# A per-tile softmax, a later Gelu table load and three reordered pieces of work in an eight-core image block kernel

## The chip, the cores and the metric

The kernel runs on all 8 cores of one Trainium2 chip, one image of 128 channels and 16 x 16 pixels on each. Every core runs the same program on its own image. The metric is the device time of the slowest core in microseconds (us).

## What is computed

Four residual layers stand one behind the other: attention, a first mixture of experts, a channel attention, and a second mixture of experts. Cut to the part that the change touches and its reader:

```python
x = x + _L0_conv_ref(_ln_c(x), ...)       # attention; inside it:
    sim  = einsum('bhid,bhjd->bhij', qh, kh)     # 256 pixels, 16 sampled positions, 8 heads
    attn = softmax(sim, axis=-1)                 # over the 16 positions
    out  = einsum('bhij,bhjd->bhid', attn, vh)   # then w_out, + b_out
t = t + _L0_ffn_ref(_ln_t(t), ...)        # 8 experts, every one run on all 256 pixels:
    h = gelu(x @ w1[e].T + b1[e]); y = h @ w2[e].T + b2[e]; out += comb[:, e] * y
x = x + _L1_conv_ref(_ln_c(x), ...)       # channel attention
t = t + _L1_ffn_ref(_ln_t(t), ...)        # a second layer of 8 experts
```

## The kernel before, in words

The program is written engine by engine, by hand: each engine has one list of instructions, run in the order in which they are written, and semaphores tie the lists together. There is no scheduler. The 256 pixels are two tiles of 128 (`TT = 2`).

**Attention, to the normalised tokens.** TensorE computes the scores of both tiles into one PSUM bank, `pC` (L387), and signals once, behind the second. VectorE takes the maximum of both tiles in one reduction (`mx`, L791), subtracts it tile by tile (L796, `cent_done`), sums the exponentials tile by tile (`sm`, L800), takes one reciprocal for both (`rs`, L802) and multiplies tile by tile (L804, `att_done`). ScalarE computes the exponentials in place (L626), loads the table for Gelu by a call of Gelu on one column (`load_table`, L580), and copies the first transposed tile (`attT`, L629). TensorE transposes both tiles (L401); VectorE copies the second (L806); TensorE multiplies each by `vo`, which completes the tokens `x1t` (L406). VectorE splits the gate weights in two parts (`gate_parts`, L809 and L810), then takes statistics of the two tiles of `x1t` (L733 and L735, `var_done`). GpSimd raises the variance to the power -1/2 (`rstd`, L984, `root_done`). VectorE normalises tile 0 (L742), ScalarE tile 1 (L586); TensorE transposes them (L344), ScalarE copies the result as `xh` (L649), VectorE makes the rest `xl` (L838), and the experts begin.

**Experts.** Each matrix product is made of three float32r products: high part times high part (`wh`, `xh`), and the two cross products with the low parts (`wl`, `xl`). The layer runs as 17 units, each hidden product (L445 to L447) followed four units later by its output product (L504 to L508). ScalarE applies Gelu, ScalarE or VectorE rounds (`hh`), VectorE makes the rest (`hl`), VectorE weighs the outputs (`prod`) and GpSimd adds them up (`acc`).

**Weights.** 16 experts' weights come in as `raw`, in a ring of 6 places, issued from the SyncE queue; from the seventh on (index 6) each load waits until both `wl` pieces of the expert six before are made (L317). A weight piece is half an expert. Pieces 0 to 9 of `wh` are rounded by ScalarE (L592), and those of later experts are cast by 11 DMAs issued from GpSimd (L979). `wl` pieces are made by VectorE (pieces 0, 1, 2, 4, 5; L726) and by GpSimd (the others; L974). The tables `HI_PIECES`, `LO_PIECES`, `POOL_CASTS` and `POOL_LO` say how many pieces stand at each place of a list.

**Filler.** `keep_clock` (L338) runs matmuls of 512 columns on zeros, `KEEP` says how many at each place; their result is never read.

Of the kernel before, what the change touches and what calls it, by code (L numbers as in the profile page):

```python
# [68 lines left out]
LO_ORDER = dict(dve=LO_DVE, pool=LO_POOL)  # L69


HI_PIECES = dict(dist=2, samples=2, x1t=3, xh=1, gelu=(0, 0, 1, 1))
LO_PIECES = dict(samples=1, kv=1, sim=1, norm1=1, resid=1)
POOL_CASTS = dict(softmax=2, norm1=9)
POOL_LO = dict(softmax=1, acc=1, norm2=2, chexp=1, norm3=2)
POOL_LO_WINDOW = ((3, 2, 2, 2, 2, 0), (3, 2, 2, 2, 0, 0))

KEEP = dict(start=12, offsets=7, samples=4, kv=1, softmax=7, norm=7, input=2, outer=4, first=1, q=1)
LEAD = 4
TAIL_AT = 11  # L80

# [23 lines left out]
def metaformer(nc, x, xt, params, weights_in, out):  # L105
    ctx = ExitStack()
    with ctx:
# [9 lines left out]
        def flat(a):  # L117
            return a.rearrange("p a b -> p (a b)")
# [146 lines left out]
        def tile(a, t):  # L265
            return a[:, t * P:(t + 1) * P]
# [65 lines left out]
        def _(pe):  # L332
            mm, transpose = nc.tensor.matmul, nc.tensor.transpose

            def keep_clock(n):

                for _ in range(n):
                    mm(pH[1][:], idle[:].to_broadcast([P, P]), idle[:].to_broadcast([P, 4 * P]), start=True, stop=True)  # L338
# [8 lines left out]
            def attention():  # L347
                pe.wait_ge(idle_ready, 1)
                keep_clock(KEEP["start"])
                pe.wait_ge(first_in, 16)  # L350
                turned(pH[0], 0).then_inc(xn0_mm, 1)
                keep_clock(KEEP["first"])

                pe.wait_ge(xn_s_done, 1)
                mm(pB[:, 0:POS], col("wq"), xn_s[:], start=True, stop=True).then_inc(q_s_mm, 1)
                keep_clock(KEEP["q"])
                pe.wait_ge(xn_c_done, 1)
                mm(pC[:, 0:PIX], col("wq"), xn_c[:], start=True, stop=True).then_inc(q_mm, 1)

                pe.wait_ge(tm_done, 1)  # L360
                mm(pA[:, 0:2 * GP], ones[:].to_broadcast([P, P]), tm[:].rearrange("p a g s -> p (a g s)"),  # L361
                   start=True, stop=True).then_inc(off_mm, 1)
                for t in range(TT):
                    last = mm(tile(pY[0], t), tile(xn_c, t), col("wq"), start=True, stop=True)
                last.then_inc(qT_mm, 1)

                keep_clock(KEEP["offsets"])

                pe.wait_ge(qT_done, 1)
                pe.wait_ge(smp_done, 1)  # L370
                for t in range(TT):
                    last = mm(pH[2][:, 0:GP], tile(qT, t), smp[:, t], start=t == 0, stop=t == TT - 1)  # L372
                last.then_inc(kvf_mm, 1)
                keep_clock(KEEP["samples"])

                pe.wait_ge(th_done, 1)
                pe.wait_ge(par_in, 16)
                pe.wait_ge(kvf_done, 1)
                mm(pA[:, 0:POS], col("wk"), kvf[:], start=True, stop=True)
                mm(pA[:, POS:2 * POS], col("wv"), kvf[:], start=True, stop=True).then_inc(kv_mm, 1)  # L380

                keep_clock(KEEP["kv"])

                pe.wait_ge(q_sb, 1)
                pe.wait_ge(kbd_done, 1)
                for t in range(TT):
                    last = mm(tile(pC, t), tile(q, t), flat(kbd[:]), start=True, stop=True)  # L387
                last.then_inc(sim_mm, 1)

                pe.wait_ge(vbd_done, 1)  # L390
                mm(pY[0][:, 0:P], flat(vbd[:]), col("wo"), start=True, stop=True).then_inc(vo_mm, 1)

                pe.wait_ge(xb_done, 1)
                for t in range(TT):
                    mm(x1t[t], tile(xb, t), ident, start=True, stop=False)
                keep_clock(KEEP["softmax"])

                heads = att[:].rearrange("p (t g) s -> p t (g s)", t=TT)
                for t in range(TT):
                    pe.wait_ge(att_done, t + 1)  # L400
                    transpose((pA, pH[0])[t][:, 0:P], heads[:, t], ident).then_inc(attT_mm, 1)  # L401

                pe.wait_ge(vo_sb, 1)
                for t in range(TT):
                    pe.wait_ge((attT0_sb, attT1_sb)[t], 1)
                    mm(x1t[t], tile(attT, t), vo[:], start=False, stop=True).then_inc(x1t_mm, 1)  # L406

                pe.wait_ge(cent_done, TT)
                mm(pC[:, 0:PIX], vo[:], attT[:], start=True, stop=True).then_inc(x1c_mm, 1)
                keep_clock(KEEP["norm"])  # L410
# [162 lines left out]
        def _(act):  # L573
# [20 lines left out]
            def attention():  # L594
                normalise(0)

                act.wait_ge(xn0_mm, 1)
                fn(xn_s[:].rearrange("p (u v) -> p u v", u=GRID), sampled(pH[0][:, 0:PIX]), ACT.Copy)\
                    .then_inc(xn_s_done, 1)
                fn(xn_c[:], pH[0][:, 0:PIX], ACT.Copy).then_inc(xn_c_done, 1)  # L600

                act.wait_ge(first_in, 16)
                act.wait_ge(q_s_mm, 1)
                fn(tg[:], pB[:, 0:POS], ACT.Gelu, bias=col("b_off1"), scale=col("w_off1")).then_inc(tg_done, 1)
                act.wait_ge(q_mm, 1)
                fn(q[:], pC[:, 0:PIX], ACT.Copy).then_inc(q_sb, 1)
                act.wait_ge(off_mm, 1)
                fn(flat(th[:]), pA[:, 0:2 * GP], ACT.Tanh).then_inc(th_done, 1)

                act.wait_ge(th_done, 1)  # L610
                rows = [a.rearrange("p (g u v) -> p g u v", u=GRID, v=GRID) for a in (dist[:, 0], th[:, 0])]
                for u in range(GRID):
                    last = fn(rows[0][:, :, u], rows[1][:, :, u], ACT.Abs, bias=col("far_y")[:, u:u + 1],
                              scale=OFFSET_SCALE * PIX_SCALE)
                last.then_inc(dist_done, 1)
                act.wait_ge(qT_mm, 1)
                fn(qT[:], pY[0][:, 0:PIX], ACT.Copy).then_inc(qT_done, 1)
                weights_hi(HI_PIECES["dist"])
                load_table(ACT.Exp)
                weights_hi(HI_PIECES["samples"])  # L620
                act.wait_ge(vo_mm, 1)
                fn(vo[:], pY[0][:, 0:P], ACT.Copy).then_inc(vo_sb, 1)
                for t in range(TT):
                    act.wait_ge(cent_done, t + 1)
                    part = att[:, t * HEADS:(t + 1) * HEADS]
                    fn(part, part, ACT.Exp).then_inc(exp_done, 1)  # L626
                load_table(ACT.Gelu)
                act.wait_ge(attT_mm, 1)
                fn(tile(attT, 0), pA[:, 0:P], ACT.Copy).then_inc(attT0_sb, 1)  # L629
                weights_hi(HI_PIECES["x1t"])  # L630
                normalise(1)

# [76 lines left out]
        def _(dve):  # L709
# [34 lines left out]
            def attention():  # L744
# [41 lines left out]
                tt(vbd[:], spread(pA[:, POS:2 * POS], 1, HEADS), spread(group, 2, POS), ALU.mult).then_inc(vbd_done, 1)  # L786

                weights_lo(LO_PIECES["sim"])
                dve.wait_ge(sim_mm, 1)
                scores = pC[:, 0:TT * GP].rearrange("p (g s) -> p g s", s=POS)  # L790
                link(red(mx[:], scores, AX, ALU.max))  # L791

                def heads(a, t):
                    return a[:, t * HEADS:(t + 1) * HEADS]
                for t in range(TT):
                    tt(heads(att, t), heads(scores, t), spread(heads(mx, t), 2, POS), ALU.subtract)\  # L796
                        .then_inc(cent_done, 1)
                for t in range(TT):
                    dve.wait_ge(exp_done, t + 1)
                    last = red(heads(sm, t), heads(att, t), AX, ALU.add)  # L800
                link(last)
                link(nc.vector.reciprocal(rs[:], sm[:]))  # L802
                for t in range(TT):
                    tt(heads(att, t), heads(att, t), spread(heads(rs, t), 2, POS), ALU.mult).then_inc(att_done, 1)  # L804
                dve.wait_ge(attT_mm, 2)
                nc.vector.tensor_copy(tile(attT, 1), pH[0][:, 0:P]).then_inc(attT1_sb, 1)  # L806
                dve.wait_ge(par_in, 16)
                gates = par[:, COL["gate0"][0]:COL["gate1"][1]].rearrange("p (l e) -> p l e", l=2)
                link(nc.vector.tensor_copy(gate_parts[:, :, 0], gates))  # L809
                tt(gate_parts[:, :, 1], gates, gate_parts[:, :, 0].bitcast(F32), ALU.subtract).then_inc(dve_const, 1)  # L810

                statistics(1, x1t)
                normalise(1, x1t)
                weights_lo(LO_PIECES["norm1"])

            def channels():
# [146 lines left out]
        def _(pool):  # L963
# [43 lines left out]
            pool.wait_ge(smp_done, 1)  # L1007
            tt(xb[:], x_c[:], col("b_out").to_broadcast([P, PIX]), ALU.add).then_inc(xb_done, 1)
            pool.wait_ge(cent_done, 1)
            weights_lo(POOL_LO["softmax"])  # L1010
            weights_hi(POOL_CASTS["softmax"])
            root(1)
            weights_hi(POOL_CASTS["norm1"])
            experts(0)
# [69 lines left out]
```

## Time and profile before

| | |
|---|---|
| median of 3 runs | 86.74 us (86.54 to 87.0) |
| the profiled execution, its own time | 86.62 us |
| its span on the slowest core (core 5) | 84.8 us |
| spans of the eight cores | 84.1 to 84.8 us |
| busy share of the span: TensorE, VectorE, ScalarE, GpSimd | 91, 71, 70, 63 % |

The span is the time from the first to the last instruction of one core; the execution's own time is 1.82 us longer than that of the slowest core. Times in the views of the trace are us from the start of that span. An engine's row in the timeline gives start, duration, engine, line, operation, what is written and read, how many instructions the row merges, and in brackets how long the engine had been idle before it and what ended that.

### The profile page before, as it was taken

The numbers are of one execution on the slowest core, as the hardware profiler recorded it, in microseconds if no ns is written. First come the engines' busy times: TensorE is split into PE (matmuls) and PEld (weight loads), VectorE is DVE, ScalarE is ACT, GpSimd is POOL, SyncE is SP. The second block draws the span as 40 slices with busy tenths as digits, with TensorE's granted clock in tenths as the row PEclk, the third lists the DMA queues.
The fourth block names the chain that finished last, engine by engine and source line by source line (L and its number), as shares of the span: only waits on it lengthen the run. The fifth ranks groups of instructions, "written<-read, shape, count | busy, mean of one in ns | idle before, by whom it ended". The sixth has DMA issues, their size and how long they took to land.

```text
span 84.8 us, 1677 instructions; the slowest of 8 cores (84.1 to 84.8 us)
## 1 busy us (share of the span) xinstructions
PE 77.3 (91%) x544; PEld 63.4 (75%) x544; DVE 60.3 (71%) x173; ACT 59.0 (70%) x139; POOL 53.4 (63%) x61
## 2 busy tenths in 40 slices
PE   5998988989999999999999979789999999999940
PEld 2333636454899999999999634529999999999930
DVE  1252488877887735669998736538798997999880
ACT  4215697793799999999899123734987995886700
POOL 1030050658978989999968098595019999998300
PEclk9999999999999999999999999999999999999999
DMA  1369999998999999999999782430000174000001
GB/s 27 108 174 216 309 309 336 305 276 288 263 288 301 290 332 307 315 365 354 313 346 267 259 340 87 99 149 8 0 0 4 36 184 163 0 0 0 0 0 62
DMA packets 4920, 15.86 MB, mean 187 GB/s; under 512 B 552, under 2 KB 1200, under 8 KB 4912
## 3 DMA queue, kind: packets, MB, share of 16 engines
q1 hardware_dynamic: 3040, 9.58, 37.1%
q0 software_dynamic: 1584, 5.77, 23.7%
q10 hardware_dynamic: 288, 0.41, 1.8%
q8 instruction: 4, 0.07, 0.3%
q14 instruction: 4, 0.03, 0.2%
HBM read 15.62 MB, written 0.14 MB: 186 GB/s over the span
## 4 chain that ended last, share of the span: by engine, by line
PE 43%; POOL 26%; issue 18%; DVE 8%; ACT 1%; POOLq 0%; DVEq 0%; ACTq 0%
POOL wl L974 14%; PE pH L338 8%; POOL wh L979 7%; PE pY L508 5%; PE pY L504 4%; PE pY L505 4%; PE pH L445 4%; PE pH L446 4%; PE pH L447 4%; POOL rstd L984 3%; POOL acc L999 2%; DVE xn L742 1%; PE pA L361 1%; PE pH L387 1%; PE pH L372 1%
## 5 line engine op out<-in xcount | busy, mean ns | idle before, releaser
L974 POOL TENSOR_TENSOR wl<-raw,wh 128x512 fp32r<-128x512 f32 x27 | 34.2, 1288 | 9.7 <-DVE comb L898 4.8
L664 ACT ACTIVATE pH<-pH,par 128x256 f32<-128x256 f32 x60 | 24.1, 450 | 3.8 <-PE pH L447 2.1
L910 DVE TENSOR_TENSOR hl<-pH,hh 128x512 fp32r<-128x512 f32 x30 | 20.4, 689 | 5.2 <-ACT hh L673 4.8
L338 PE MATMUL pH<-idle 128*128 128x512 bf16 x62 | 18.3, 432 | 0.9 <-DVE idle L953 0.9
L504 PE MATMUL pY<-hh,wh 128*128 128x256 f32 x64 | 18.3, 287 | 0.0
L508 PE MATMUL pY<-hl,wh 128*128 128x256 f32 x64 | 18.1, 283 | 0.0
L505 PE MATMUL pY<-hh,wl 128*128 128x256 f32 x64 | 17.8, 279 | 0.0
L445 PE MATMUL pH<-xh,wh 128*128 128x256 f32 x56 | 16.0, 286 | 0.0
L446 PE MATMUL pH<-xh,wl 128*128 128x256 f32 x56 | 15.8, 283 | 0.0
L447 PE MATMUL pH<-xl,wh 128*128 128x256 f32 x56 | 15.8, 282 | 0.0
L673 ACT ACTIVATE hh<-pH 128x512 fp32r<-128x512 f32 x19 | 11.4, 600 | 1.6
L338 PEld LDWEIGHTS pH<-idle 128*128 128x128 bf16 x62 | 6.8, 113 | 7.4 <-issue 2.8
L505 PEld LDWEIGHTS pY<-hh,wl 128*128 128x128 f32 x64 | 12.1, 190 | 0.0
L504 PEld LDWEIGHTS pY<-hh,wh 128*128 128x128 f32 x64 | 12.1, 189 | 0.0
L508 PEld LDWEIGHTS pY<-hl,wh 128*128 128x128 f32 x64 | 12.0, 187 | 0.0
L447 PEld LDWEIGHTS pH<-xl,wh 128*128 128x128 f32 x56 | 10.7, 190 | 0.0
L446 PEld LDWEIGHTS pH<-xh,wl 128*128 128x128 f32 x56 | 10.7, 190 | 0.0
L445 PEld LDWEIGHTS pH<-xh,wh 128*128 128x128 f32 x56 | 10.6, 189 | 0.0
L999 POOL TENSOR_TENSOR acc<-acc,prod 128x256 f32<-128x256 f32 x10 | 7.4, 737 | 1.8 <-DVE prod L924 1.6
L908 DVE CAST hh<-pH 128x512 fp32r<-128x512 f32 x11 | 7.5, 683 | 0.8 <-ACT pH L664 0.7
L984 POOL TENSOR_TENSOR rstd<-mv,half 128x2 f32<-128x2 f32 x4 | 2.9, 716 | 8.1 <-DVE mv L735 8.1
L924 DVE SCALAR_TENSOR_TENSOR prod<-pY,par,cb 128x256 f32<-128x256 f32 x15 | 7.2, 477 | 0.7 <-issue 0.6
(212 smaller groups left out, 112.1 us busy)
## 6 DMA issues: line engine op xcount, KB each, us to landing
raw<-in_weights SPq DMA_DIRECT2D x16, 512.0 KB, 8.7
wh<-in_weights POOLq DMA_DIRECT2D x11, 512.0 KB, 15.4
cb<-comb_rows SPq DMA_DIRECT2D x2, 384.0 KB, 5.2
par<-in_params ACTq DMA_DIRECT2D x1, 249.5 KB, 6.7
par<-in_params ACTq DMA_DIRECT2D x1, 152.0 KB, 3.0
xt_in<-in_xt SPq DMA_DIRECT2D x1, 128.0 KB, 2.8
x_c<-in_x SPq DMA_DIRECT2D x1, 128.0 KB, 6.6
out<-x_moe SPq DMA_DIRECT2D x1, 128.0 KB, 1.8
```

The source lines that it names most:

```text
L338: mm(pH[1][:], idle[:].to_broadcast([P, P]), idle[:].to_broadcast([P, 4 * P]), start=True, stop=True)
L445: mm(bank, hi, mh, start=first, stop=False)
L446: mm(bank, lo, mh, start=False, stop=False)
L447: return mm(bank, hi, ml, start=False, stop=last)
L504: mm(y, hi, ring(hh, K)[:, part], start=j == 0, stop=False)
L505: mm(y, lo, ring(hh, K)[:, part], start=False, stop=False)
L508: last = mm(y, hi, ring(hl, K)[:, part], start=False, stop=j == J - 1)
L664: last = fn(one, one, ACT.Gelu, bias=col(f"b1_{n}")[:, t:t + 1])
L673: fn(ring(hh, K), unit_bank(u), ACT.Copy).then_inc(hi_act, 1)
L910: tt(ring(hl, K), unit, ring(hh, K).bitcast(F32), ALU.subtract).then_inc(lo_done, 1)
L974: tt(w_rows(wl, i), raw_rows(i), w_rows(wh, i).bitcast(F32), ALU.subtract).then_inc(w_lo["pool"], 1)
L999: tt(acc[:], (resid[n] if e == 0 else acc)[:], prod[:, e % 2], ALU.add).then_inc(acc_done, 1)
```

## The change

Five things are done. (1) The softmax goes tile by tile: the scores of tile 1 go to the bank `pY[1]`, each tile has its own signal, and VectorE has a maximum, a reciprocal and a multiplication for each tile. (2) ScalarE loads the Gelu table behind the copy of `attT`, not ahead of it. (3) One `wh` piece of ScalarE moves from ahead of tile 1's normalisation to behind the copy of `xh`. (4) VectorE makes the gate parts behind the normalisation of tile 0, not ahead of the statistics. (5) GpSimd issues its first two casting DMAs first, and makes its `wl` piece behind the second `att_done`. Of the filler, 7 matmuls ahead of both transpositions become 4 ahead of the first and 2 ahead of the second.

```diff
-HI_PIECES = dict(dist=2, samples=2, x1t=3, xh=1, gelu=(0, 0, 1, 1))
+HI_PIECES = dict(dist=2, samples=2, x1t=2, xh=2, gelu=(0, 0, 1, 1))
-KEEP = dict(... softmax=7, ...)
+KEEP = dict(... softmax=(4, 2), ...)
@@ TensorE
                 for t in range(TT):
-                    last = mm(tile(pC, t), tile(q, t), flat(kbd[:]), start=True, stop=True)
-                last.then_inc(sim_mm, 1)
+                    mm((pC, pY[1])[t][:, 0:GP], tile(q, t), flat(kbd[:]), start=True, stop=True).then_inc(sim_mm, 1)
...
-                keep_clock(KEEP["softmax"])
                 heads = att[:].rearrange("p (t g) s -> p t (g s)", t=TT)
                 for t in range(TT):
+                    keep_clock(KEEP["softmax"][t])
                     pe.wait_ge(att_done, t + 1)
                     transpose((pA, pH[0])[t][:, 0:P], heads[:, t], ident).then_inc(attT_mm, 1)
@@ ScalarE
-                load_table(ACT.Gelu)
                 act.wait_ge(attT_mm, 1)
                 fn(tile(attT, 0), pA[:, 0:P], ACT.Copy).then_inc(attT0_sb, 1)
+                load_table(ACT.Gelu)
                 weights_hi(HI_PIECES["x1t"])
                 normalise(1)
@@ VectorE
                 weights_lo(LO_PIECES["sim"])
-                dve.wait_ge(sim_mm, 1)
-                scores = pC[:, 0:TT * GP].rearrange("p (g s) -> p g s", s=POS)
-                link(red(mx[:], scores, AX, ALU.max))
...
                 for t in range(TT):
-                    tt(heads(att, t), heads(scores, t), spread(heads(mx, t), 2, POS), ALU.subtract)\
+                    dve.wait_ge(sim_mm, t + 1)
+                    scores = (pC, pY[1])[t][:, 0:GP].rearrange("p (g s) -> p g s", s=POS)
+                    link(red(heads(mx, t), scores, AX, ALU.max))
+                    tt(heads(att, t), scores, spread(heads(mx, t), 2, POS), ALU.subtract)\
                         .then_inc(cent_done, 1)
                 for t in range(TT):
                     dve.wait_ge(exp_done, t + 1)
-                    last = red(heads(sm, t), heads(att, t), AX, ALU.add)
-                link(last)
-                link(nc.vector.reciprocal(rs[:], sm[:]))
-                for t in range(TT):
+                    link(red(heads(sm, t), heads(att, t), AX, ALU.add))
+                    link(nc.vector.reciprocal(heads(rs, t), heads(sm, t)))
                     tt(heads(att, t), heads(att, t), spread(heads(rs, t), 2, POS), ALU.mult).then_inc(att_done, 1)
                 dve.wait_ge(attT_mm, 2)
                 nc.vector.tensor_copy(tile(attT, 1), pH[0][:, 0:P]).then_inc(attT1_sb, 1)
+
+                statistics(1, x1t)
+                normalise(1, x1t)
                 dve.wait_ge(par_in, 16)
                 gates = par[:, COL["gate0"][0]:COL["gate1"][1]].rearrange("p (l e) -> p l e", l=2)
                 link(nc.vector.tensor_copy(gate_parts[:, :, 0], gates))
                 tt(gate_parts[:, :, 1], gates, gate_parts[:, :, 0].bitcast(F32), ALU.subtract).then_inc(dve_const, 1)
-
-                statistics(1, x1t)
-                normalise(1, x1t)
                 weights_lo(LO_PIECES["norm1"])
@@ GpSimd
             pool.wait_ge(cent_done, 1)
+            weights_hi(POOL_CASTS["softmax"])
+            pool.wait_ge(att_done, TT)
             weights_lo(POOL_LO["softmax"])
-            weights_hi(POOL_CASTS["softmax"])
             root(1)
```

`link(ins)` makes VectorE wait for the end of `ins` before its next instruction.

VectorE's list from the last piece of `wl` in the attention to the first of the statistics, before (`mx` the maxima, `sm` the sums, `rs` the reciprocals):

```order
L726 TENSOR_TENSOR wl<-raw,wh 128x512
L791 TENSOR_REDUCE mx<-pH 128x16
L796 TENSOR_TENSOR att<-pH,mx 128x128 x2
L800 TENSOR_REDUCE sm<-att 128x8 x2
L802 RECIPROCAL rs<-sm 128x16
L804 TENSOR_TENSOR att<-att,rs 128x128 x2
L806 COPY attT<-pH 128x128
L809 CAST gate_parts<-par 128x2x8
L810 TENSOR_TENSOR gate_parts<-par,gate_parts 128x2x8
L733 BN_STATS bns<-pB 128x6
```

The same place in the changed kernel:

```order
L724 TENSOR_TENSOR wl<-raw,wh 128x512
L793 TENSOR_REDUCE mx<-pH 128x8
L794 TENSOR_TENSOR att<-pH,mx 128x128
L793 TENSOR_REDUCE mx<-pY 128x8
L794 TENSOR_TENSOR att<-pY,mx 128x128
L798 TENSOR_REDUCE sm<-att 128x8
L799 RECIPROCAL rs<-sm 128x8
L800 TENSOR_TENSOR att<-att,rs 128x128
L798 TENSOR_REDUCE sm<-att 128x8
L799 RECIPROCAL rs<-sm 128x8
L800 TENSOR_TENSOR att<-att,rs 128x128
L802 COPY attT<-pH 128x128
```

The maximum and the reciprocal stand twice, on half the columns, and tile 0's multiplication stands ahead of tile 1's sum; the statistics follow the copy directly.

ScalarE's list from the exponentials to the first Gelu of the experts, before:

```order
L626 ACTIVATE att<-att 128x128 x2
L580 ACT_TABLE_LOAD
L580 ACTIVATE table_load<-half 128x1
L629 ACTIVATE attT<-pA 128x128
L592 ACTIVATE wh<-raw 128x512 x3
L586 ACTIVATE xn<-xn,rstd 128x128
L649 ACTIVATE xh<-pA 128x256
L592 ACTIVATE wh<-raw 128x512
```

And in the changed kernel:

```order
L624 ACTIVATE att<-att 128x128 x2
L626 ACTIVATE attT<-pA 128x128
L578 ACT_TABLE_LOAD
L578 ACTIVATE table_load<-half 128x1
L590 ACTIVATE wh<-raw 128x512 x2
L584 ACTIVATE xn<-xn,rstd 128x128
L647 ACTIVATE xh<-pA 128x256
L590 ACTIVATE wh<-raw 128x512 x2
```

The table load and its one-column call now stand behind the copy of `attT`, and one of three `wh` pieces has gone behind `xh`.

## Rows read from the trace of the kernel before

**Rows 1.** Windows: length, busy of PE, PEld, DVE, ACT, POOL, clock, DMA, GB/s

```profile
14.00:21.50 7.50, 6.91 (x36) 3.88 (x36) 5.70 (x20) 5.15 (x13) 4.53 (x7) 1.00 0.97 293
22.70:46.80 24.10, 24.10 (x204) 23.92 (x203) 18.47 (x45) 23.12 (x54) 21.63 (x23) 1.00 1.08 314
```

**Rows 2.** Timeline of VectorE, 14 to 21.6 us

```profile
14.04 0.68 DVE L726 TENSOR_TENSOR wl<-raw,wh 128x512 fp32r<-128x512 f32 x1
14.79 0.42 DVE L791 TENSOR_REDUCE mx<-pH 128x16 f32<-128x256 f32 x1
15.25 0.49 DVE L796 TENSOR_TENSOR att<-pH,mx 128x128 f32<-128x128 f32 x2
15.92 0.48 DVE L800 TENSOR_REDUCE sm<-att 128x8 f32<-128x128 f32 x2 [0.18 <-ACT att L626]
16.44 0.25 DVE L802 RECIPROCAL rs<-sm 128x16 f32<-128x16 f32 x1
16.73 0.51 DVE L804 TENSOR_TENSOR att<-att,rs 128x128 f32<-128x128 f32 x2
17.65 0.29 DVE L806 COPY attT<-pH 128x128 f32<-128x128 f32 x1 [0.42 <-PE pH L401]
17.86 0.22 DVE L809 CAST gate_parts<-par 128x16 fp32r<-128x16 f32 x1
...
18.41 0.30 DVE L733 BATCH_NORM_STATS2 bns<-pB 128x6 f32<-128x128 f32 x1
...
18.85 0.26 DVE L733 BATCH_NORM_STATS2 bns<-pH 128x6 f32<-128x128 f32 x1
...
21.53 0.42 DVE L838 TENSOR_TENSOR xl<-pA,xh 128x256 fp32r<-128x256 f32 x1 [0.35 <-ACT xh L649]
```

**Rows 3.** Timeline of VectorE cut at 15.45 us: the first L796 alone

```profile
15.25 0.29 DVE L796 TENSOR_TENSOR att<-pH,mx 128x128 f32<-128x128 f32 x1
```

**Rows 4.** Timeline of TensorE, 14 to 18.4 us

```profile
14.07 0.68 PE L387 MATMUL pH<-kbd,q 128*128 128x128 f32 x4 [0.25 <-DVE kbd L785]
...
15.26 1.69 PE L338 MATMUL pH<-idle 128*128 128x512 bf16 x7
17.09 0.33 PE L401 MATMUL pA<-par,att 128*128 128x128 f32 x1
...
17.91 0.46 PE L406 MATMUL pB<-vo,attT 128*128 128x128 f32 x2 [0.29 <-ACT attT L629]
```

**Rows 5.** Timeline of ScalarE, 15.5 to 23.4 us

```profile
15.57 0.51 ACT L626 ACTIVATE att<-att 128x128 f32<-128x128 f32 x2 [0.28 <-DVE att L796]
16.10 1.28 ACT L580 ACT_TABLE_LOAD   x1
...
17.50 0.26 ACT L629 ACTIVATE attT<-pA 128x128 f32<-128x128 f32 x1
17.66 1.66 ACT L592 ACTIVATE wh<-raw 128x512 fp32r<-128x512 f32 x3
20.23 0.40 ACT L586 ACTIVATE xn<-xn,rstd 128x128 f32<-128x128 f32 x1 [0.92 <-POOL rstd L984]
...
22.57 0.81 ACT L664 ACTIVATE pH<-pH,par 128x256 f32<-128x256 f32 x2 [0.56 <-PE pH L482]
```

**Rows 6.** Timeline of GpSimd, 15.6 to 39.6 us

```profile
15.62 1.26 POOL L974 TENSOR_TENSOR wl<-raw,wh 128x512 fp32r<-128x512 f32 x1 [3.06 <-DVE att L796]
16.82 1.25 POOL L979 DMA_DIRECT2D wh<-in_weights  x2
19.43 0.71 POOL L984 TENSOR_TENSOR rstd<-mv,half 128x2 f32<-128x2 f32 x1 [1.35 <-DVE mv L735]
...
37.07 2.54 POOL L974 TENSOR_TENSOR wl<-raw,wh 128x512 fp32r<-128x512 f32 x2
```

**Rows 7.** DMA issues of the page: count, size of one, us from issue to landing

```profile
raw<-in_weights SPq DMA_DIRECT2D x16, 512.0 KB, 8.7
```

**Rows 8.** Timeline of TensorE at the start of the program

```profile
0.94 5.30 PE L338 MATMUL pH<-idle 128*128 128x512 bf16 x12 [0.94 <-DVE idle L953]
```

More of the change, by code:

```diff
@@ L76 @@
 POOL_LO_WINDOW = ((3, 2, 2, 2, 2, 0), (3, 2, 2, 2, 0, 0))
-KEEP = dict(start=12, offsets=7, samples=4, kv=1, softmax=7, norm=7, input=2, outer=4, first=1, q=1)
+KEEP = dict(start=12, offsets=7, samples=4, kv=1, softmax=(4, 2), norm=7, input=2, outer=4, first=1, q=1)
 LEAD = 4
```

## The prediction

> **What bounds the kernel now.** I read the windows first. From 22.70 to 46.80 us, the first layer of experts, TensorE is busy for 24.10 us of 24.10 at a granted clock of 1.00 [rows 1]. Whatever happens in there on other engines is cover, and this stretch can only begin earlier or later. What the change edits lies ahead of it, from 14 to 21.5 us. There TensorE is busy 6.91 of 7.50 us, but much of that is filler [rows 1, 4], so the stretch is set by a relay between engines. The timelines show the relay, one engine at a time. On VectorE [rows 2] it is maxima 14.79, differences 15.25, sums 15.92, reciprocal 16.44, multiplications 16.73 to 17.24. Then comes TensorE's transposition, 17.09 and 0.33 long [rows 4], then two copies, ScalarE's for tile 0 from 17.50 to 17.76 [rows 5] and VectorE's for tile 1 from 17.65 to 17.94 [rows 2]. TensorE starts x1t of tile 0 at 17.91, 0.15 us behind ScalarE's copy, and ends it at 18.37 [rows 4]. The statistics start at 18.41 for tile 0 and 18.85 for tile 1 [rows 2], GpSimd's rstd at 19.43 [rows 6], ScalarE's half of the normalisation at 20.23 [rows 5], and xl at 21.53 [rows 2]. So the question is by how much the second tile's statistics (18.85) move, since from there to the experts nothing is changed but work laid beside the relay.
>
> About what a measurement of this kernel can tell from no change is 0.5%, 0.43 us.
>
> **Term 1, the softmax by tiles.** First what pipelining gives: one difference of 128 columns takes 0.29 us alone [rows 3] and two take 0.49 [rows 2], so an independent instruction starts 0.20 behind the one before, and a linked one 0.04 behind its end (14.79 + 0.42 = 15.21 against 15.25 [rows 2]). A reduction of 128 columns is 0.29 by the same reading of the sums (0.48 for two), and the maximum of 256 columns is 0.42 [rows 2], so a split maximum costs 0.29 twice. For the reciprocal, 0.25 at 16 columns [rows 2], I take 0.21 at 8. Its bounds are half of it (0.13) and all of it.
>
> The start: the wl piece begins at 14.04, its successor could follow 0.61 behind it (the piece takes 0.68 and the next unlinked one overlaps its last 0.07), but now waits until the scores of both tiles are there at 14.75 [rows 2, 4]. With a signal for tile 0 alone, the first maximum starts at 14.65, 0.14 earlier. Then: maximum 14.65 to 14.94, difference of tile 0 14.98 to 15.26, maximum of tile 1 from 15.18 to 15.47, its difference 15.51 to 15.80. ScalarE's exponential takes 0.30 (two in 0.51 [rows 5]) and begins 0.03 behind a difference, so tile 0 is ready by 15.59. Its sum starts 0.20 behind tile 1's difference, 15.71 to 15.99, reciprocal 16.03 to 16.24, multiplication 16.28 to 16.57. Before it ended near 17.02, so **tile 0 gains 0.45**. Tile 1: sum 16.48 to 16.76, reciprocal 16.80 to 17.01, multiplication 17.05 to 17.33, against 17.24 before, so **tile 1 loses 0.09**.
>
> **Term 2, from att to the statistics.** Tile 0 is transposed from 16.62 to 16.95, and ScalarE, which now has no table load ahead of it, copies it from 16.98 to 17.24. Before, the load ran from 16.10 to 17.38 with its one-column call behind it, and the copy started at 17.50 although its input was there at 17.42 [rows 4, 5]. So the load cost 0.08 there, and if it had stayed in place it would now end at about 17.2 and cost 0.35 on tile 0. Tile 0's product waits in TensorE's list behind the second transposition (17.39) and ends at about 18.0, so its statistics start at 18.02. Tile 1 is what ends last: transposed 17.39 to 17.72, copied 17.75 to 18.04, product from 18.19 (the 0.15 of tile 0) to 18.65 (its 0.46 [rows 4]), statistics at 18.69. That is 0.16 ahead of 18.85. The four statistics instructions are no longer one run behind tile 0's product (0.44 from the first to the third [rows 2]); only the last pair stands behind tile 1. **Sum so far: 0.16 us earlier.** Bounds: without any overlap on VectorE tile 1's multiplication would end at 17.86, and the statistics would be 0.4 later than now; the other end is tile 1's product arriving as tile 0's pair ends (18.46), 0.39 earlier.
>
> **Term 3, what is laid beside the relay.** ScalarE: copy until 17.24, load and one-column call until the next instruction starts, 1.40 (16.10 to 17.50 [rows 5]), so 18.66, then two wh pieces. Three take 1.66 and each further one 0.52 [rows 5], so 1.14, ending at 19.80. Its half of the normalisation is due at 20.23 - 0.16 = 20.07, so 0.27 is left and the price is nothing. With three pieces it would have been 0.25 late. The piece put behind xh costs 0.52, and ScalarE had 0.56 idle there ahead of the first Gelu [rows 5], so nothing, at most 0.05. VectorE: the two gate instructions now stand between xn and a wl piece. They cost at most 0.55 (17.86 to the statistics at 18.41) and about 0.34 by their own lengths, against 0.35 of idle ahead of xl [rows 2]. That is nothing, at most 0.2 on xl alone, which TensorE reads only behind four other products. GpSimd: casts from 15.33 for 1.25, then it waits for the second att_done at 17.33, wl piece until 18.66, rstd due at 19.27: 0.6 left [rows 6], nothing. Queued behind that wl piece is SyncE's load of expert 7's weights (index from 0), which is issued about 1.8 later, at 18.7. It lands 8.7 behind that [rows 7], about 27.4, and GpSimd's pieces of that expert begin at 37.07 [rows 6]: nothing. The two casts are issued 1.3 earlier into DMA queues that are busy 0.97 of the time [rows 1]; nobody waits for raw in this stretch, so nothing, bounds plus or minus 0.1. The filler: seven 512-column matmuls took 1.69 [rows 4]. Four end near 16.3 and two near 17.25, both ahead of the att_done behind them, so nothing, unless the clock falls (below).
>
> One contention is removed. GpSimd's wl piece ran from 15.62 to 16.88 [rows 6] beside the first multiplication, which has two inputs in SBUF. The two multiplications took 0.51 where the two differences, with an input in PSUM, took 0.49 [rows 2], so at most 0.02 to 0.03 is lost there, and I counted 0.29 each. The Trainium skill, "SBUF — State Buffer", section "Who interferes with whom", says that such a VectorE instruction and a GpSimd instruction that reads SBUF block each other fully, whichever starts first. By that rule the first multiplication would have stood still from 16.73 to 16.88 and the change would gain up to 0.15; the row does not show such a block, as both multiplications are over by 17.24.
>
> **Sum.** 0.16 us off the start of the experts, kept to the end because TensorE is full from there: the profiled execution goes from 86.62 to 86.46. That execution lies 0.12 below the median of 86.74, so on the median the forecast is 86.6.
>
> **The rivals.**
> *A, more than worked out.* If VectorE's small instructions are shorter without GpSimd beside them and tile 1's product arrives with the end of tile 0's statistics, the gain is 0.39 plus the 0.15 by which a split chain could start or overlap earlier, so 0.5: 86.2. For it: tile 0 is 0.45 ahead. Against: tile 1 carries three linked pairs more. Chance 0.18.
> *B, the second tile pays.* VectorE's instructions do not overlap as in rows 2, because of the signals between them. Statistics 0.2 to 0.4 later: 87.0, inside no change for most of that. Chance 0.09.
> *C, ScalarE becomes the last to arrive (the other side).* The place is between the copy of attT and the normalisation of tile 1. It decides once load and pieces take over 0.27 more than in rows 5. If a load behind a copy costs twice its row, 1.28 more, the pieces end at 21.08, 1.01 behind 20.07, and the start of the experts is 0.85 later than before: 87.6. Against it: the load of rows 5 starts 0.02 behind the exponentials and is over in 1.28. Chance 0.07. The Trainium skill, "ScalarE: Activation LUTs", section "What ACT_TABLE_LOAD costs", gives 1.28 for the load and 1.38 for a drain with every switch of the set, which is such a doubling; the trace has the first number and no sign of the second.
> *D, the clock.* One filler matmul less, and a new wait between the transpositions. Against it: granted clock 1.00 through the stretch [rows 1]. If it fell to the lower level (1.2 GHz of 2.4), its price shows at the start, where 12 filler matmuls take 5.30, 0.44 each [rows 8], against 1.69 for seven, 0.24 each [rows 4]. Five us at that pace in the experts would lose about 2.3: 89. Chance 0.04.
> *E, no effect at all:* the raw or cast transfers or something in the relay that I hold to be covered gives the 0.16 back, 86.75. It lies inside the forecast's band, and takes 0.12 of the chance.
>
> **How the numbers follow.** Forecast 0.50, A 0.18, B 0.09, C 0.07, D 0.04, E 0.12. Faster by over 0.5%: A, and a little of the forecast's own spread, 0.20. Slower by over 0.5%: C, D and the tail of B, 0.13. Same: the rest, 0.67. The range takes in A and B with the spread of the three runs (86.54 to 87.0) and leaves out C and D: 86.1 to 87.05.
>
> **What would show each step.** Right: first multiplication ending near 16.6 and the second near 17.3, ScalarE's copy near 17.0 with the load behind it, second statistics near 18.7, rstd near 19.3, ScalarE's wait for it about 0.3 in place of 0.92, first Gelu of the experts 0.16 earlier, no hole in TensorE's row from there on. Wrong: second statistics at or behind 18.85 (B), ScalarE going from a piece into xn without waiting for rstd (C), a PEclk below 1.00 or filler 0.44 apart (D), statistics of tile 1 ahead of 18.5 (A).

## The result, and the profile after

The changed kernel takes 86.58 us (median of 20 runs, 86.28 to 86.9) against 86.88 for the kernel before (20 runs beside it). The ratio is 0.9964, 95% interval 0.9948 to 0.9979, so about 0.31 us less, with 0.18 to 0.45 in the interval. That is less than the 0.5% (0.43 us) that the prediction took as the least that can be told from no change, but the interval leaves out a ratio of 1: a small gain, and a clear one. All ratios here leave out the few executions in which the cores of one half of the chip show a lower granted clock and a longer time, such as one of 93.48 us of the kernel before.

I follow the relay by two marks, the start of VectorE's wl piece ahead of the maxima, and the start of TensorE's first xh product. Before, they lie 7.51 us apart on core 5 (14.04 and 21.55) and 7.41 to 7.52 on the others. In the changed kernel they lie 7.27 to 7.30 apart on all eight cores. The second mark on core 5 is this row of TensorE's timeline, first before, then in the changed kernel:

```profile
21.55 0.39 PE L478 MATMUL pH<-xh,wh 128*128 128x256 f32 x1
21.37 0.39 PE L476 MATMUL pH<-xh,wh 128*128 128x256 f32 x1
```

From that product to the end of the span it is 63.05 to 63.24 us on the cores of the changed kernel and 63.11 to 63.55 before. Core 5 again, VectorE's timeline of the changed kernel:

```profile
14.07 0.69 DVE L724 TENSOR_TENSOR wl<-raw,wh 128x512 fp32r<-128x512 f32 x1
14.68 0.28 DVE L793 TENSOR_REDUCE mx<-pH 128x8 f32<-128x128 f32 x1
...
16.28 0.29 DVE L800 TENSOR_TENSOR att<-att,rs 128x128 f32<-128x128 f32 x1
...
17.04 0.29 DVE L800 TENSOR_TENSOR att<-att,rs 128x128 f32<-128x128 f32 x1
17.75 0.29 DVE L802 COPY attT<-pH 128x128 f32<-128x128 f32 x1 [0.42 <-PE pH L399]
17.98 0.30 DVE L731 BATCH_NORM_STATS2 bns<-pB 128x6 f32<-128x128 f32 x1
...
18.63 0.30 DVE L731 BATCH_NORM_STATS2 bns<-pH 128x6 f32<-128x128 f32 x1
```

Against [rows 2], tile 0's multiplication ends at 16.57 where it ended near 17.02, tile 1's ends at 17.33 where it ended at 17.24, and tile 1's statistics start at 18.63, not 18.85. ScalarE's timeline on the same core:

```profile
16.99 0.28 ACT L626 ACTIVATE attT<-pA 128x128 f32<-128x128 f32 x1 [0.83 <-PE pA L399]
17.29 1.28 ACT L578 ACT_TABLE_LOAD   x1
...
18.69 1.13 ACT L590 ACTIVATE wh<-raw 128x512 fp32r<-128x512 f32 x2
20.05 0.40 ACT L584 ACTIVATE xn<-xn,rstd 128x128 f32<-128x128 f32 x1 [0.23 <-POOL rstd L980]
```

GpSimd's timeline, same core:

```profile
17.42 1.26 POOL L970 TENSOR_TENSOR wl<-raw,wh 128x512 fp32r<-128x512 f32 x1 [0.56 <-DVE att L800]
19.23 0.72 POOL L980 TENSOR_TENSOR rstd<-mv,half 128x2 f32<-128x2 f32 x1 [0.56 <-DVE mv L733]
```

TensorE's timeline, same core (second transposition, and the two products of x1t):

```profile
17.39 0.33 PE L399 MATMUL pH<-par,att 128*128 128x128 f32 x1
17.55 0.40 PE L404 MATMUL pB<-vo,attT 128*128 128x128 f32 x2
18.10 0.49 PE L404 MATMUL pH<-vo,attT 128*128 128x128 f32 x2 [0.15 <-DVE attT L802]
```

ScalarE waits 0.23 for rstd where it waited 0.92 [rows 5]: its slack is nearly used up, as worked out. GpSimd's rstd comes 5.16 behind the wl mark, before 5.39 [rows 2, 6]. Tile 1's product starts 0.06 behind the copy's end (18.04), not the 0.15 that tile 0's took in [rows 4, 5].

The slowest core is another matter. It is core 1 here, with its span of 85.1, and its wl piece starts at 14.58, half a us later than core 5's, because ScalarE had waited for weights, as its timeline shows:

```profile
13.85 1.15 ACT L590 ACTIVATE wh<-raw 128x512 fp32r<-128x512 f32 x2 [0.61 <-DMA raw<-in_weights]
```

### The profile page after: what moved, and what is told of

It reads as the page before. It is cut to its first block, busy times and chain, and to the rows that moved or that the text cites. A ratio compares the mean times of both kernels' runs of the same rounds, so it can differ in the third digit from the quotient of the medians.

```text
span 85.1 us, 1677 instructions; the slowest of 8 cores (83.9 to 85.1 us)
## 1 busy us (share of the span) xinstructions
PE 76.1 (89%) x543; PEld 62.9 (74%) x543; DVE 60.7 (71%) x175; ACT 59.3 (70%) x139; POOL 53.1 (62%) x61
## 4 chain that ended last, share of the span: by engine, by line
PE 33%; POOL 23%; issue 17%; DMA 14%; DVE 8%; ACT 1%; SPq 1%; POOLq 0%; DVEq 0%
POOL wl L970 13%; DMA raw<-in_weights 11%; POOL wh L975 5%; PE pY L506 5%; PE pY L502 4%; PE pY L503 4%; PE pH L443 4%; PE pH L444 4%; PE pH L445 4%; DMA xt_in<-in_xt 4%; POOL rstd L980 3%; POOL acc L995 2%; PE pH L338 1%; DVE xn L740 1%; DVE wl L724 1%
## 5 line engine op out<-in xcount | busy, mean ns | idle before, releaser
L338 PE MATMUL pH<-idle 128*128 128x512 bf16 x61 | 17.1, 410 | 0.9 <-DVE idle L949 0.9
L975 POOL DMA_DIRECT2D wh<-in_weights x11 | 6.1, 584 | 3.6 <-DVE att L794 3.6
## 6 DMA issues: line engine op xcount, KB each, us to landing
wh<-in_weights POOLq DMA_DIRECT2D x11, 512.0 KB, 15.5
```

Of the source, the lines that this page charges most:

```text
L975: nc.gpsimd.dma_start(flat(wh[e // E][:, e % E]), weights_in[e // E, e % E])\
```

## The experiments

My theory was that tile 1's chain sets the statistics, and that the parts only gain together: the split brings tile 0 early, and the table load and the gate instructions would each stand in its way. GpSimd's piece I held to cost nothing. The rivals were that one part gains alone, and rivals C and D of the prediction.

**The split alone.** The kernel before with the softmax part of the diff above and its filler of 4 and 2, nothing else.

> The kernel before with the softmax by tiles alone (and its filler 4 and 2). I measure the relay from the start of VectorE's wl piece ahead of the maxima to TensorE's first xh product: 7.51 us before, 7.29 in the changed kernel. My theory, that the parts only work together: tile 0's att is ready 0.45 early, but the table load still stands ahead of its copy and ends at about the old time, and the two gate instructions still stand ahead of the statistics, so the relay is 7.45 to 7.55 and the time is that of before within 0.1 us. Rival, that the split alone is what gains: relay 7.3, time 0.25 us below before.

Measured: relay 7.54 to 7.56 on all cores, ratio to before 1.0 (0.9975 to 1.0024). So the split alone gains nothing, as my theory had it. This run leaves all the obstacles in place at once; the runs below put them back one by one. But one cause was not on my list. VectorE's timeline on core 7:

```profile
16.35 0.50 DVE L801 TENSOR_TENSOR att<-att,rs 128x128 f32<-128x128 f32 x1
```

GpSimd's on the same core:

```profile
15.44 1.26 POOL L971 TENSOR_TENSOR wl<-raw,wh 128x512 fp32r<-128x512 f32 x1 [3.02 <-DVE att L795]
```

Tile 0's multiplication takes 0.50, where it takes 0.29 in the changed kernel. GpSimd's piece ends at 16.70, and the multiplication at 16.85. A run below isolates this.

**The rest alone.** The changed kernel with both tiles' maximum, reciprocal and scores together again (the softmax part of the diff undone, filler 7).

> The changed kernel with the softmax of both tiles together as before, all other parts kept. My theory: the copy of tile 0 can start at most 0.08 us earlier, the statistics follow, relay 7.42 to 7.48, time 0.05 below before. Rival, that laying the work aside is what gains and the split is for nothing: relay 7.3, time 0.25 below before.

Measured: 7.46 or 7.47 on six cores, 7.31 and 7.42 on two whose wl piece itself was late; ratio 0.9995 (0.9968 to 1.0022). As expected: 0.05 in the relay, nothing in the time.

**The gate instructions first.**

```diff
-                statistics(1, x1t)
-                normalise(1, x1t)
                 dve.wait_ge(par_in, 16)
...
                 tt(gate_parts[:, :, 1], gates, ...).then_inc(dve_const, 1)
+                statistics(1, x1t)
+                normalise(1, x1t)
```

> The changed kernel with the two gate instructions back ahead of the statistics. My theory: they take 0.4 us of VectorE behind the copy of tile 1, so tile 0's first statistics go from 17.98 to 18.4 and tile 1's from 18.63 to 18.85: relay 7.50 to 7.55, the whole gain is lost. Rival, that tile 1's product is last and they are hidden ahead of it: relay 7.29 to 7.33.

Measured: relay 7.88 to 7.90, ratio 1.0049 (1.0021 to 1.0077). The direction held, but the loss in the relay is 0.60, more than twice what I expected, and the kernel is slower than before the change. VectorE's timeline on core 4:

```profile
17.90 0.75 DVE L805 CAST gate_parts<-par 128x16 fp32r<-128x16 f32 x1
18.68 0.17 DVE L806 TENSOR_TENSOR gate_parts<-par,gate_parts 128x16 fp32r<-128x16 f32 x1
```

GpSimd's on the same core:

```profile
17.35 1.26 POOL L970 TENSOR_TENSOR wl<-raw,wh 128x512 fp32r<-128x512 f32 x1 [0.56 <-DVE att L800]
```

A cast of 16 columns takes 0.75 beside GpSimd's piece; behind the normalisation, where GpSimd issues DMAs, it takes 0.17. Two parts of the change hang together: once GpSimd's piece stands behind att, the gate cast must not stand there.

**The table load ahead of the copy.**

```diff
+                load_table(ACT.Gelu)
                 act.wait_ge(attT_mm, 1)
                 fn(tile(attT, 0), pA[:, 0:P], ACT.Copy).then_inc(attT0_sb, 1)
-                load_table(ACT.Gelu)
```

> The changed kernel with the table load back ahead of the copy of tile 0. My theory: the copy waits for the load and starts 3.45 us behind the wl piece's start instead of about 2.9, tile 0's product ends 0.4 us later, tile 1's product queues behind it and its statistics follow tile 0's: relay 7.45 to 7.52. Rival, that only tile 1 counts: relay 7.29 to 7.33.

Measured: relay 7.53 to 7.55, ratio 1.0004 (0.9975 to 1.0033). The whole gain is lost, a little more than expected. Tile 0's late product pushes tile 1's back in TensorE's list.

**Three wh pieces ahead of the normalisation.** `HI_PIECES`: x1t=3, xh=1.

> The changed kernel with three wh pieces ahead of tile 1's normalisation and one behind xh, as before. ScalarE's wait for rstd is 0.22 us in the changed kernel and a piece costs 0.52. My theory: the normalisation starts 0.30 later and the relay is 7.55 to 7.60. Rival, that TensorE waits for tile 0 first and hides it: relay 7.29 to 7.40.

Measured: 7.40 or 7.41, at the upper end of the rival and well below my theory. ScalarE goes from the pieces into xn 0.20 late, and the relay is 0.12 longer; that TensorE hides the rest because it takes tile 0 first is argued from its order, not shown apart. The part is worth 0.12 us in the relay, half of the whole gain. Its total time was not measured closely enough to show it.

**GpSimd's piece beside the softmax.**

```diff
             pool.wait_ge(cent_done, 1)
-            weights_hi(POOL_CASTS["softmax"])
-            pool.wait_ge(att_done, TT)
             weights_lo(POOL_LO["softmax"])
+            weights_hi(POOL_CASTS["softmax"])
```

> The changed kernel with GpSimd's wl piece back behind the first cent_done, ahead of the casts and beside the softmax. By the rows before, nothing: VectorE's softmax instructions keep their lengths to 0.03 us each and the relay is 7.28 to 7.33. By the rule of a full block between VectorE's multiplications with two SBUF inputs and GpSimd's read (the Trainium skill, SBUF — State Buffer), the first multiplication would stand still until GpSimd's piece is over, some 0.3 us, and the relay would be 7.5 or more.

Measured: 7.49 to 7.51 on all cores of the one run, 0.21 more than in the changed kernel. My reading fell. VectorE's timeline on core 0:

```profile
15.97 0.20 DVE L799 RECIPROCAL rs<-sm 128x8 f32<-128x8 f32 x1
16.21 0.51 DVE L800 TENSOR_TENSOR att<-att,rs 128x128 f32<-128x128 f32 x1
16.64 0.27 DVE L798 TENSOR_REDUCE sm<-att 128x8 f32<-128x128 f32 x1
```

GpSimd's on the same core:

```profile
15.30 1.27 POOL L970 TENSOR_TENSOR wl<-raw,wh 128x512 fp32r<-128x512 f32 x1 [2.77 <-DVE att L794]
```

The reduction and the reciprocal beside the piece keep their lengths. The multiplication, two inputs in SBUF, ends at 16.72; less its own 0.29 it began to run at 16.43, 0.14 ahead of the recorded end of GpSimd's piece (16.57). By the same working it is 0.14 in the split alone (16.56 against 16.70) and 0.13 for the gate cast (18.48 against 18.61). Take that back to the kernel before: the piece ended at 16.88 [rows 6], so the block ended near 16.74, and the multiplication was issued at 16.73 [rows 2]. So, by this working, it had no block to show because it came just as the block ended. The Trainium skill, "SBUF — State Buffer", "Who interferes with whom", has these two instructions block each other fully, and names the cast too; here both agree, with that 0.14 taken off.

**Two loads.** `load_table(ACT.Exp)` ahead of the Gelu load.

> The changed kernel with a second table load (Exp) ahead of the Gelu load, behind the copy of tile 0: 1.40 us more on ScalarE. It puts a price on rival C. With 0.22 us of wait to use up: tile 1's normalisation starts 1.18 later, relay 8.45 to 8.50, time 1.2 us above the changed kernel's. Rival, that a load behind a copy is cheaper or partly hidden: relay below 8.2.

Measured (one run): 7.28 to 7.30, no cost, and it tells nothing of a load: Exp's table was still in place, and the trace has no second load instruction, only one more one-column call. So it was done again with a table that is not in place:

```diff
+                load_table(ACT.Sigmoid)
                 load_table(ACT.Gelu)
```

> The changed kernel with a load of Sigmoid's table ahead of Gelu's behind the copy of tile 0, since the second load of the earlier trial turned out to be none (Exp's table was still in place). ScalarE then has 1.40 us more. It has 0.22 us of wait, and a late tile 1 is hidden for another 0.1, as three pieces ahead of the normalisation showed: relay from wl to the first xh product 7.29 + 1.1 = 8.35 to 8.45, time 1.1 us above the changed kernel. Rival, that a load costs its row of 1.28 only when the engine has run dry and more behind a copy: relay 8.6 or more.

Measured: 8.38 to 8.40, time 87.66 in the one run. ScalarE's timeline, core 3:

```profile
16.92 0.28 ACT L626 ACTIVATE attT<-pA 128x128 f32<-128x128 f32 x1 [0.83 <-PE pA L399]
17.22 1.28 ACT L578 ACT_TABLE_LOAD   x1
...
18.72 1.28 ACT L578 ACT_TABLE_LOAD   x1
...
20.13 1.14 ACT L590 ACTIVATE wh<-raw 128x512 fp32r<-128x512 f32 x2
21.17 0.39 ACT L584 ACTIVATE xn<-xn,rstd 128x128 f32<-128x128 f32 x1
```

The second load and its call put the wh pieces 1.50 later (6.12 behind the wl mark, 4.62 in the changed kernel), not 1.40, and the relay is 1.10 longer. So a late ScalarE does set the relay, as rival C had it: for 1.28 more the prediction worked out 0.85 over the kernel before, and here, for 1.50 more, it is 0.88. But the condition of C does not hold: a load behind a copy costs 1.28 and starts 0.02 behind it. The drain of 1.38 that the Trainium skill ("ScalarE: Activation LUTs", "What ACT_TABLE_LOAD costs") adds to a switch is not in these rows.

**No filler.** `KEEP`: softmax=(0, 0).

> The changed kernel without the 4 and 2 filler matmuls ahead of the transpositions. Theory, that they only fill: the granted clock stays 1.00 from 14 to 22 us on every core, relay 7.27 to 7.30, time as the changed kernel. Rival D, the clock: the granted clock falls to the lower level in the stretch behind, xh products start 0.24 apart where they are 0.12 apart now, and the time is 1 us or more longer.

Measured: ratio 1.0111 (1.0076 to 1.0145); all five runs lie between 87.56 and 87.91. In the profiled one five cores have relays of 7.28 or 7.29, and cores 0, 2 and 4 have 8.82, 8.77 and 8.44. Core 4's windows (length, busy time of TensorE, its loads, VectorE, ScalarE, GpSimd, then granted clock):

```profile
13.00:15.00 2.00, 1.75 (x13) 1.48 (x14) 1.79 (x6) 1.35 (x5) 0.00 (x0) 1.00 0.96 297
15.00:17.00 2.00, 0.73 (x5) 0.35 (x3) 1.83 (x9) 0.95 (x4) 1.25 (x2) 1.00 0.98 313
17.00:18.00 1.00, 0.68 (x3) 0.61 (x3) 0.43 (x2) 0.98 (x2) 0.65 (x1) 0.56 1.20 406
18.00:20.00 2.00, 2.00 (x7) 1.23 (x6) 1.47 (x6) 1.75 (x4) 0.99 (x2) 0.50 0.96 311
20.00:21.00 1.00, 1.00 (x5) 0.44 (x4) 0.59 (x4) 0.40 (x1) 1.00 (x3) 0.73 1.10 389
```

TensorE was busy 0.73 of 2.00 us from 15 to 17, and then the granted clock fell to 0.50, the lower of its levels, 1.2 GHz, for some three us. On core 3 TensorE was busy 0.72 of the same two us and its clock stayed at 1.00, so which cores fall is open. In the other four runs it is two to seven cores that have a mean granted clock of 0.98 and spans of 85.4 to 86.1 us, so some core is late in every run.

Where the time goes is not mainly in the products of x1t. On core 4 they are slow (tile 1's takes 0.80 against 0.49) and rstd is 0.46 late. On cores 0 and 2 the clock falls only behind 18 us, rstd comes 5.14 and 5.15 behind the wl mark, as in the changed kernel, and the relay still is 1.5 longer. What is slow there is the filler that is left, seven matmuls in TensorE's list ahead of the transposition of the normalised tokens. TensorE on core 2 of this run, and then on core 5 of the changed kernel:

```profile
18.50 3.10 PE L338 MATMUL pH<-idle 128*128 128x512 bf16 x7
21.40 0.63 PE L344 MATMUL pA<-par,xn 128*128 128x128 f32 x2
```

```profile
18.86 1.69 PE L338 MATMUL pH<-idle 128*128 128x512 bf16 x7
20.45 0.44 PE L344 MATMUL pA<-par,xn 128*128 128x128 f32 x2
```

ScalarE's half of the normalisation starts at 19.69 on core 2 and takes 0.40, so its result waits some 1.3 us for the filler. The clock was back at 1.00 before the first xh product. Rival D is real without this filler, at 1.2 to 1.5 us in the relay of three cores; with 4 and 2 the granted clock stays at 1.00 from 14 to 23 us on every core of the changed kernel's profile. How few would do, and what the fall would cost without the seven behind it, was not tried.

**wl piece 2 on GpSimd.**

```diff
-LO_DVE = (0, 1, 2, 4, 5)
-LO_POOL = (3, 6, ...
+LO_DVE = (0, 1, 4, 5)
+LO_POOL = (2, 3, 6, ...
-LO_PIECES = dict(... sim=1, ...)
+LO_PIECES = dict(... sim=0, ...)
-POOL_LO = dict(softmax=1, ...)
+POOL_LO = dict(xb=1, softmax=1, ...)
             tt(xb[:], x_c[:], ...).then_inc(xb_done, 1)
+            weights_lo(POOL_LO["xb"])
             pool.wait_ge(cent_done, 1)
```

> A new version: of the changed kernel, wl piece 2 goes from VectorE, ahead of the maxima, to GpSimd, behind xb, where it is idle for 3 us. In the changed kernel's profile this piece holds the maximum back by about 0.2 us on every core, and on the two slowest cores by 0.45 to 0.75, because expert 1's weights had come late. Relay from the start of kbd to the first xh product: 7.68 on undisturbed cores now, 7.48 expected, on all cores, with no core above 7.6. Time: 0.2 us below the changed kernel if late weights do not set the slowest core, 0.4 to 0.6 below it if they do. Rival, that ScalarE's own wait for the same weights ahead of vo and the exponentials takes its place: slow cores stay slow, time at most 0.2 below.

The mark kbd is VectorE's instruction of that name, 0.44 ahead of the scores. Measured: from kbd to the first xh product 7.61 to 7.63 on all cores (7.68 or 7.69 on four cores of the changed kernel, up to 8.34 on the others), ratio 0.9959 (0.9945 to 0.9973), which the changed kernel's 0.9964 cannot be told from. I had the gain on quiet cores too large (0.06, not 0.20): the maximum then waits for the scores themselves, 0.94 behind kbd's start where it was 1.00 to 1.09. The late weights did lose their grip, as two cores on which ScalarE had waited 0.23 and 0.35 for them show no delay; yet the median hardly moved. So a gain of 0.4 to 0.6 from late expert-1 weights is excluded, and they are not what mostly makes the slowest core. In this profile the slowest is core 6, which takes 63.78 us from its first xh product to the end of its span where five cores take 63.10 to 63.25; it lags behind them only in the second layer of experts, at a granted clock of 1.00. And kbd itself starts between 12.98 and 14.00 us on the cores of these profiles; neither spread was followed to its cause.

**Softmax in pairs.** A new version, out of the lengths above: both maxima, both differences, both sums, both reciprocals, both multiplications, each waiting for its own input alone.

```diff
-                    link(red(heads(mx, t), scores, AX, ALU.max))
-                    tt(heads(att, t), scores, ...).then_inc(cent_done, 1)
+                    made.append(step(red(heads(mx, t), scores[t], AX, ALU.max)))
+                for t in range(TT):
+                    dve.wait_ge(dve_step, made[t])
+                    tt(heads(att, t), scores[t], ...).then_inc(cent_done, 1)
...
-KEEP = dict(... softmax=(4, 2), ...)
+KEEP = dict(... softmax=(5, 0), ...)
```

Here `step` signals `dve_step` without waiting; sums, reciprocals and multiplications follow in the same form. The filler moves too, to 5 and 0.

> A new version: of the changed kernel, VectorE's ten softmax instructions in pairs (both maxima, both differences, both sums, both reciprocals, both multiplications), each waiting only for its own input, in place of a chain for each tile; filler 5 ahead of the first transposition and none between. Each instruction of a linked chain costs its whole length plus 0.04 us, while a pair hides 0.1 of each behind the other. Worked out: tile 0's multiplication ends 0.15 later, tile 1's 0.35 earlier, tile 1's last statistics start 0.2 earlier, since tile 0's product and statistics come last then. ScalarE's pieces end 0.1 behind rstd. Relay 7.08 to 7.18, time 0.1 to 0.2 below the changed kernel. Rival: ScalarE's lateness eats it, relay 7.2 to 7.3.

Measured: relay 7.05 to 7.07 on all cores, a little better than the 7.08 to 7.18 expected, median 86.17 against 86.71 for before on the same chip, ratio 0.9938 (0.9917 to 0.9959). The rival did not come: ScalarE goes from its pieces into xn without a wait, and rstd and the relay both gain 0.23 on the changed kernel. VectorE, core 5:

```profile
15.11 0.28 DVE L798 TENSOR_REDUCE mx<-pH 128x8 f32<-128x128 f32 x1
15.31 0.28 DVE L798 TENSOR_REDUCE mx<-pY 128x8 f32<-128x128 f32 x1
...
16.16 0.49 DVE L805 TENSOR_REDUCE sm<-att 128x8 f32<-128x128 f32 x2 [0.18 <-ACT att L624]
16.57 0.32 DVE L808 RECIPROCAL rs<-sm 128x8 f32<-128x8 f32 x2
16.80 0.48 DVE L811 TENSOR_TENSOR att<-att,rs 128x128 f32<-128x128 f32 x2
17.71 0.29 DVE L813 COPY attT<-pH 128x128 f32<-128x128 f32 x1 [0.42 <-PE pH L399]
18.42 0.30 DVE L731 BATCH_NORM_STATS2 bns<-pB 128x6 f32<-128x128 f32 x1 [0.43 <-PE pB L404]
```

From the first maximum to the end of the last multiplication it is 2.17 us, against 2.65 in the changed kernel and 2.45 before [rows 2]. So 0.48 is gained there, and 0.23 of it in the relay: the statistics now wait for tile 0's product (0.43 in the last row), which comes from ScalarE's copy.

**Pairs with piece 2 on GpSimd.**

> The paired version with wl piece 2 on GpSimd behind xb as well. Relay from kbd to the first xh product: 7.68 in the changed kernel, 7.62 with the piece moved alone, 7.42 to 7.50 here; time 0.2 to 0.25 below the changed kernel, ratio to the kernel before 0.993 to 0.995. Rival as with the paired version.

Measured: 7.41 to 7.43 from kbd, ratio 0.9937 (0.9914 to 0.996): as expected in the relay, and no faster than the pairs alone. The simpler one is the version to keep: its ratio lies below the changed kernel's, with intervals that overlap between 0.9948 and 0.9959. The two were not timed side by side; the relay, 7.06 against 7.29 on all cores, is the firmer sign.

## Why the prediction was right, and where not

*The number.* The forecast of 86.6 lies 0.02 from the measured 86.58, and that is partly luck. It stood for a gain of 0.16, and 0.31 was measured; the kernel before came out at 86.88 in the 20 runs beside the change, 0.14 above the median from which the forecast was taken, and the two misses cancel.

*What bounds.* Right. TensorE is busy 24.08 us of 24.08 in the experts of core 5 (from 22.52 us), as before, and what the relay gains is kept.

*Term 1.* Right to a few hundredths. Measured against the wl mark, tile 0's multiplication ends 2.50 behind it (forecast 2.53) and tile 1's 3.26 (3.29). The reciprocal at 8 columns is 0.20 (taken 0.21).

*Term 2.* The mechanism was right, the size too small: 0.16 forecast, and 0.23 in the trace (rstd 5.16 against 5.39; the second mark moves by the same on most cores). The mis-sized piece is mainly tile 1's product. I gave it the 0.15 between copy and product of [rows 4, 5], and it took 0.06, with 0.49 for 0.46. The statistics therefore start 4.56 behind the mark and not 4.65. Whether the rest of the measured 0.31 (0.08) is more than scatter of the slowest of eight cores, the interval leaves open.

*Term 3.* ScalarE's margin (0.27 forecast, 0.23 measured) and what three pieces would do were right in kind; three pieces are 0.20 late where I had 0.25, and that costs only 0.12. The gate instructions take VectorE's idle time as forecast (xl without a wait, and no delay at TensorE). "Nobody waits for raw in this stretch" was wrong on some cores: ScalarE's piece 2 does, 0.61 on the slowest of the changed kernel. It waits 0.15 to 0.37 on three cores of the split alone too, where GpSimd keeps its old order, so the earlier casts are not needed for it.

*The contention.* This step failed. I read from one row that GpSimd's piece costs the multiplications 0.02 to 0.03 at most and gave part 5 no worth. The row was measured where the two just missed each other. Once the split brings the multiplication forward, the piece costs 0.21, nearly the whole gain. The forecast's sum did not suffer, since it used 0.29, the length without the piece.

*Rivals.* A did not come: tile 1 stayed last. B fell: the overlap is as in [rows 2]. C and D are real mechanisms with prices of about 1.1 and 1.2 to 1.5 in the relay, and neither condition is met here. D had its price in the wrong place, a slow pace into the experts: the clock was back before them, and the loss is mostly filler at half pace ahead of a transposition. E is excluded by the ratio's interval, and by the relay of all eight cores.

## What to carry to other kernels

A split into tiles gains only when every engine between the early tile and its use is free at that moment, so move first what stands in its place (a table load, a small side task, a piece on a neighbouring engine that blocks it), and expect the split alone, or the moves alone, to measure as nothing. If a row shows no contention, look whether the two instructions really overlapped, and ask what happens when the change moves one of them. On short linked chains, interleave two of them rather than run one behind the other: each instruction then starts 0.20 behind its neighbour's start, where in a chain it starts 0.03 to 0.04 behind the end of the one before. Filler ahead of an instruction that matters is not free once the clock falls: it then takes nearly twice as long.

## What the runs showed of the hardware

VectorE's cast of 16 columns takes 0.17 alone and 0.75 beside a GpSimd instruction that reads and writes SBUF; a multiplication with two SBUF inputs takes 0.29 and 0.50; reductions and reciprocals are untouched. The block ended about 0.14 us ahead of the recorded end of GpSimd's instruction. It works the other way too: GpSimd's xb took 1.09 in the kernel before, issued 0.07 behind the start of a VectorE wl piece, and 0.61 on core 6 of the kernel with piece 2 on GpSimd, where late data had it start as that piece ended. And 6 matmuls that nobody reads are worth about 1.5% of the time here (ratio 1.0111 without them, 0.9964 with them), much of it because seven others behind them then run at the lower clock (3.10 us, against 1.69).
